# Moving the recurrence's imaginary products from GpSimd to VectorE in the joined stage of a two-layer mixture-of-experts kernel

### Which function is being tuned?

```python
# shapes: x (4, 1024, 256)
def _L1_attn_ref(x, phazor_real, phazor_imag, ...):
    ph = exp(-(phazor_real**2 + phazor_imag**2)) * exp(1j * arctan2(phazor_imag, phazor_real))
    prog = ph[None, :] ** arange(length)[:, None]
    filt = prog * (phazor_init_real + 1j * phazor_init_imag)
    conv = ifft(fft(filt) * fft(x))[:, :length, :]         # a causal convolution
    return (conv + last * prog * ph).real
...
x = x + gb * _L0_ffn_ref(h, ...)                           # its gather and sum: "combine"
h = _layernorm(x) * (1 + ca) + sa
x = x + ga * _L1_attn_ref(h, ...)                          # "scan", "difference", "add_recurrence"
h = _layernorm(x) * (1 + cb) + sb
x = x + gb * _L1_ffn_ref(h, ...)                           # top 2 of 8, capacity 1281: "route", "send"
```

### What does the change do?

GpSimd's `before_scan` and `past_scan` are removed; VectorE does their products next to its own. GpSimd's list is rewritten to gathers and scatters alone. Before, it was: products of batch 0, gather(2), products of batch 1, gather(3), products of batch 2, send(0), products of batch 3, send(1), send(2), send(3). Now it is gather(2), send(0), gather(3), send(1), send(2), send(3).

```diff
@@ -2419,20 +2419,6 @@
                                                 bass.IndirectOffsetOnAxis(ap=get0[:, c, T:T + 1], axis=0)
                                                 ).then_inc(fetched[t], 16)
 
-            def before_scan(b):
-
-                pool.wait_ge(hT_done, (b + 1) * KD * NGB)
-                if b > 0:
-                    pool.wait_ge(y_ready, b * KD)
-                for k in range(KD):
-                    pool.tensor_tensor(r[:, k, 1, :], coef[:, 1, k, :], hT[:, k, :], ALU.mult).then_inc(pre_im, 1)
-
-            def past_scan(b):
-
-                for k in range(KD):
-                    pool.wait_ge(scanned, (b * KD + k) * 2 + 2)
-                    pool.tensor_tensor(r[:, k, 1, :], rot[:, 1, k, 0:SEQ], r[:, k, 1, :], ALU.mult).then_inc(turned_im, 1)
-
             slots = env["slots1"].ap()
 
             def send(b):
@@ -2453,15 +2439,10 @@
             pool.memset(count[:, :], 0.0).then_inc(const_ready, 1)
             pool.wait_ge(env["zeroed"], 16 * env["zero_dmas"])
             gather(1)
-            for p in range(1, BATCH + 3):
-                if p - 1 < BATCH:
-                    before_scan(p - 1)
-                if p - 1 < BATCH:
-                    past_scan(p - 1)
-                if 0 <= p - 3:
-                    send(p - 3)
-                if p + 1 < BATCH:
-                    gather(p + 1)
+            for b in range(BATCH):
+                if b + 2 < BATCH:
+                    gather(b + 2)
+                send(b)
             for i in range(2):
                 pool.wait_ge(sent[i], 16 * NT)
 
@@ -2725,7 +2706,8 @@
                 if b > 0:
                     dve.wait_ge(y_ready, b * KD)
                 for k in range(KD):
-                    dve.tensor_tensor(r[:, k, 0, :], coef[:, 0, k, :], hT[:, k, :], ALU.mult).then_inc(pre_re, 1)
+                    for i, ready in enumerate((pre_re, pre_im)):
+                        dve.tensor_tensor(r[:, k, i, :], coef[:, i, k, :], hT[:, k, :], ALU.mult).then_inc(ready, 1)
                 dve.wait_ge(derived, 6)
                 for k in range(KD):
                     decay = rho[:, k:k + 1].to_broadcast([P, SEQ])
@@ -2733,8 +2715,9 @@
                         dve.wait_ge(ready, b * KD + k + 1)
                         dve.tensor_tensor_scan(r[:, k, i, :], decay, r[:, k, i, :], first_c[:, i, k, b:b + 1],
                                                ALU.mult, ALU.add).then_inc(scanned, 1)
-                    dve.wait_ge(scanned, (b * KD + k) * 2 + 1)
-                    dve.tensor_tensor(r[:, k, 0, :], rot[:, 0, k, 0:SEQ], r[:, k, 0, :], ALU.mult).then_inc(turned_re, 1)
+                    for i, ready in enumerate((turned_re, turned_im)):
+                        dve.wait_ge(scanned, (b * KD + k) * 2 + i + 1)
+                        dve.tensor_tensor(r[:, k, i, :], rot[:, i, k, 0:SEQ], r[:, k, i, :], ALU.mult).then_inc(ready, 1)
 
             def difference(b):
```

### What does the profiler show before the change?

One profiled execution on the slowest core, in us unless ns is written; L12 is line 12 of the kernel. 1 busy time (PEld: TensorE's weight loads), 2 busy tenths in 40 slices (PEclk: granted clock), 3 DMA queues, 4 the chain that ended last, 5 costly groups with the idle time before them and its releaser, 6 DMA issues. The chain is left out here.

```text
span 2073.8 us, 26748 instructions
## 1 busy us (share of the span) xinstructions
PE 1621.7 (78%) x8992; PEld 1279.3 (62%) x8992; DVE 1276.2 (62%) x2584; ACT 884.3 (43%) x1533; POOL 632.6 (31%) x426
## 2 busy tenths in 40 slices
PE   5989897955999269999999635542399999999870
PEld 2434353513888268888888424432399999989870
DVE  4767676764675757777777489995234343343465
ACT  1675747561433135454444225432245343453320
POOL 4002020001144634333344456445211100111246
PEclk8989798986988679999999856765699999999985
DMA  8400000000011544444443411002213222122225
GB/s 293 178 1 2 1 0 0 1 1 30 1 41 41 188 137 152 150 138 140 139 148 117 148 54 54 28 34 72 93 37 91 75 92 75 41 85 75 77 71 165
DMA packets 116797, 169.27 MB, mean 82 GB/s; under 512 B 9960, under 2 KB 84584, under 8 KB 116592
## 3 DMA queue, kind: packets, MB, share of 16 engines
q1 hardware_dynamic: 104432, 134.75, 19.9%
q0 software_dynamic: 12288, 33.57, 5.0%
HBM read 106.10 MB, written 62.18 MB: 81 GB/s over the span
## 5 line engine op out<-in xcount | busy, mean ns | idle before, releaser
L2170 PE MATMUL ex_gp<-ex_hT,w_part 128*128 128x432 f32 x1152 | 249.4, 372 | 28.8 <-DVE ex_aT L2276 25.4
L2170 PEld LDWEIGHTS ex_gp<-ex_hT,w_part 128*128 128x128 f32 x1152 | 222.3, 196 | 44.4 <-DVE ex_aT L2276 31.3
L2199 PE MATMUL ex_yp<-ex_aT,w_part 128*128 128x432 f32 x1152 | 231.4, 360 | 0.0
L2228 ACT ACTIVATE ex_gp<-ex_gp 128x432 f32<-128x432 f32 x192 | 99.7, 519 | 297.8 <-PE ex_gp L2170 297.8
L2199 PEld LDWEIGHTS ex_yp<-ex_aT,w_part 128*128 128x128 f32 x1152 | 214.8, 188 | 8.7
L2276 DVE TENSOR_TENSOR ex_aT<-ex_gp,ex_aT 128x432 fp32r<-128x432 f32 x192 | 114.0, 606 | 134.9 <-ACT ex_aT L2232 134.9
L2136 POOL TENSOR_TENSOR w_part<-staging_all,w_part 128x2048 fp32r<-128x2048 f32 x14 | 63.8, 4580 | 377.4 <-ACT w_part L2224 377.4
L2031 DVE TENSOR_TENSOR ex_aT<-ex_a,ex_aT 128x512 fp32r<-128x512 f32 x92 | 160.2, 1741 | 2.3
L1969 PE MATMUL ex_dd<-ex_w_part,ex_aT 128*128 128x256 f32 x1104 | 143.5, 287 | 1.7
L1958 PE MATMUL ex_gp<-ex_hT,ex_w_part 128*128 128x512 f32 x552 | 142.1, 393 | 2.1 <-DVE ex_hT L2020 2.1
L1958 PE MATMUL ex_up<-ex_hT,ex_w_part 128*128 128x512 f32 x552 | 140.7, 391 | 0.0
(11 more groups left out here) (363 smaller groups left out, 3314.6 us busy)
## 6 DMA issues: line engine op xcount, KB each, us to landing
slots<-zero SPq DMA_DIRECT2D x70, 256.0 KB, 4.2
staging_all<-L_ffn_w SPq DMA_DIRECT2D x16, 1024.0 KB, 9.3
ex_rows<-slots SPq DMA_DIRECT2D x23, 512.0 KB, 4.0
y<-ex_ysb SPq DMA_DIRECT2D x23, 512.0 KB, 3.0
ex_rows<-slots SPq DMA_DIRECT2D x24, 432.0 KB
y<-ex_ysb SPq DMA_DIRECT2D x24, 432.0 KB
staging_all<-L_ffn_gate_w SPq DMA_DIRECT2D x12, 512.0 KB, 4.9
staging_all<-L_ffn_up_w SPq DMA_DIRECT2D x12, 512.0 KB, 5.9
```

The costliest lines, as they stand in the source:

```text
L2170: mm = pe.matmul(gp[f % NA][:, 0:BLK], w_part[s // NB1 % 2][:, pw, c:c + P], hT[:, ph, k, :], start=k == 0 and q == 0, stop=k == KD - 1 an ...
L2199: mm = pe.matmul(yp[j][:, 0:BLK], w[:, pw, c:c + P], aT[:, pa, k, :], start=k == 0 and q == 0, stop=k == FK - 1 and q == 2)
L2228: act.activation(gp[f % NA][:, 0:BLK], gp[f % NA][:, 0:BLK], ACT.Silu).then_inc(a_ready, 1)
```

### How long did it take before?

| | before |
|---|---|
| median of 3 runs | 2075.22 us (2074.92 to 2077.33) |
| profiled execution, its own time | 2075.51 us |
| its span in the profile | 2073.8 us |
| TensorE busy | 1621.7 us (78%) |
| VectorE busy | 1276.2 us (62%) |
| ScalarE busy | 884.3 us (43%) |
| GpSimd busy | 632.6 us (31%) |
| VectorE busy from 1250 to 1400 us | 140.8 of 150 us |
| GpSimd busy from 1250 to 1400 us | 77.7 of 150 us |

### What was expected?

VectorE was taken to set the joined stage's pace, with GpSimd's new order making it wait: 2075.2 us before, plus 16 us of waiting and 0.6 us in period 4, gave about 2091.8 us, range 2084 to 2100.

### Did it help?

Change in run time: +0.94%.

| | before | after |
|---|---|---|
| median | 2076.27 us | 2095.98 us (2092.98 to 2098.39) |
| ratio after to before, 95% interval | | 1.0094 (1.0076 to 1.0111) |
| profiled execution, span | 2073.8 us | 2093.8 us |
| VectorE busy | 1276.2 us | 1269.9 us |
| GpSimd busy | 632.6 us | 604.4 us |

The change makes the kernel 19.7 us slower, although VectorE, with 16 products more, is busy 6.3 us less. Both engines that the change touches have less busy time. From the first dispatch of send(3), near the end of the stage, to the end of the span it is 626.9 us before and 627.1 us after, so the loss lies ahead of it; from the products of batch 0 to that dispatch TensorE is busy for 105.4 us before and 105.3 us after. It is looked for in the waits of the stage.

The account below looks back on a forecast made before the run.

Parts of the forecast that it names:

- the order of GpSimd's list: GpSimd, joined stage: gather(3) now stands behind send(0), which waits for batch 0's routing; 16 us of waiting on VectorE.
- the first gated addition of period 3: VectorE, period 3: comes at about 1347.5 us, not at 1331.3 us, 16 us of waiting.
- The products pay for themselves: VectorE: products add 4.7 us per period, but lifted slowdown returns more; by arithmetic alone the stage gains some 4 us.
- the dispatches of the scatter: GpSimd, send(0): 16 dispatches at 1.32 us each with their gaps, 21.1 us, ending at 1324 us.
- Batch 0 was routed: Ahead of send(0) on GpSimd: batch 0 routed at about 1303 us instead of 1307.9 us.
- landing and weighing: ScalarE, first four tiles of batch 3: 4 us allowed after their eight gathers, from 1334 to 1338 us.
- the first tiles kept for the scatter: ScalarE: 9.4 us from the start of batch 1's normalisation for the router to the first kept tiles.
- The stage behind the gated addition: Rest of the stage follows the wait unchanged, except 0.6 us more in period 4.

### Why was the prediction right, and where it was mis-sized?

The forecast was 2091.8 us (2084 to 2100), measured were 2095.98 us: slower, inside the range, 4.2 us above the forecast. Of these, 1.1 us are the kernel before, taken as 2075.2 us and now 2076.27 us.

- **The main cause: the order of GpSimd's list.** The prediction said that the gather of batch 3 now waits behind the scatter of batch 0, that ScalarE therefore stands still ahead of the router's normalisation, and that VectorE waits for that. This is what happened: ScalarE stood still for 33.60 us until the first gather of batch 3 had landed, and VectorE for 27.39 us ahead of the first gated addition of period 3 (it adds a tile that comes out of that normalisation to the residual). With that gather alone put back ahead of the scatter, and all products left on VectorE, the kernel took 2066.47 us: the order costs 29.5 us, and the kernel is only 19.7 us slower because the move of the products gives some of it back. With only the first four tiles gathered ahead it took 2075.54 us, so the four tiles that ScalarE weighs first carry most of it.

- **The products pay for themselves, as forecast, and somewhat more.** The prediction put four products of 1.18 us per period on VectorE and gave back what GpSimd's products had stretched, for a gain of some 4 us. The products take 4.63 us a period, the 16 scans fall from 49.3 to 36.8 us, and VectorE's busy time falls by 6.3 us in spite of 18.9 us of new work, so 25 us of stretching went. With the gather put back ahead, the stage is 5.3 us shorter than before in the trace. When GpSimd in addition multiplied into a tile that nobody reads, at the places of the old products, the time rose by 22.9 us, to 2089.38 us. In the trace before, with GpSimd multiplying from 1307.90 to 1312.56 us, eight statistics operations of VectorE, each with one input, ran in their usual 2.7 us, and the next operation, a 128x8 subtraction of two inputs, took 1.86 us instead of 0.17 us. The Trainium skill, page "SBUF — State Buffer", section "Who interferes with whom", says that a VectorE instruction with two SBUF inputs contends with a GpSimd instruction that reads SBUF, and that one with at most one SBUF input, outside the modes that use two ports, does not. The trace agrees with both: 2.7 us for the statistics, 1.86 us for the subtraction.

- **The term that was mis-sized: the dispatches of the scatter.** The prediction took 1.32 us for each of the sixteen of batch 0, gaps included, 21.1 us, from their mean before. They had run there beside VectorE's lighter work; now they run beside the products, scans and turns of batch 2, where most take 1.9 to 3 us, and the sixteen took 28.6 us. The change itself had moved them there. With the recurrence of batch 2 left out, they took 20.5 us and the kernel 2087.51 us, 8.5 us less. This term came out 7.5 us longer than forecast, more than the whole miss. In all, counted from the products of batch 0, the first gated addition of period 3 came 21.2 us later than before, where 16 us were forecast.

- **Smaller terms went the other way.** Batch 0 was routed 7.3 us earlier, counted from the products of batch 0, where 5 us were forecast, and the first dispatch of its scatter followed 0.9 us later; landing and weighing took 2.6 us behind the last of the eight dispatches, where 4 us were allowed. From the start of the normalisation for the router to the first tiles kept for the scatter it took 9.2 us, as in the trace before (the prediction read 9.4 us there). The stage behind the gated addition grew by 0.8 us (0.6 forecast).

### What carries over to other kernels?

When work is taken off an engine that also issues transfers, what is left in its list has to be ordered anew, by when each transfer is needed and by what it has to wait for: the kernel lost 29.5 us because a gather that was ready to go stood behind a scatter that had to wait for the routing. The products themselves belonged on VectorE, because on GpSimd they took more from VectorE (25 us) than VectorE needs to do them itself (19 us). A dispatch's mean duration holds only for the neighbours that it had: look at what runs beside it in its new place.

### What did the runs show of the hardware?

- A dispatch of an indirect transfer on GpSimd takes 0.97 us next to an idle VectorE, or next to its small operations, and mostly 1.9 to 3 us beside VectorE's two-input products, scans and turns of 128x1024; the sixteen of a batch grow from 20.5 to 28.6 us. It is one-sided: a scan pair takes 4.59 us beside the dispatches, which is also what it took in the kernel before where GpSimd was through with its products.
- GpSimd's product of 128x1024 lasts 3.25 us beside a scan pair and delays the pair by 2.1 us (6.67 against 4.59 us). Where VectorE did mostly one-input statistics beside them, two such products took 4.66 us, 2.33 us each, so the slowing goes both ways. Cut into four pieces it delays the pair by 0.9 us (5.48 us), but the turns as well, 3.34 us for two instead of 2.33 us.
